# A graph network's second layer: sums added to the dense rows by VectorE and the rows transposed, instead of products with the identity

## The chip, the core and the metric

The kernel runs on one core of a Trainium2 chip. Its engines work side by side, each through its own queue in order, and wait for each other by semaphores: TensorE (PE: matrix products and transposes into the eight banks of PSUM), VectorE (DVE), ScalarE (ACT), GpSimd (POOL, which here issues the indirect DMAs) and SyncE (SP, which issues the plain DMAs). The metric is the device time of one execution in microseconds.

## The reference

Two blocks, each with a layer norm and a rectifier ahead and a residual sum behind. The first is a graph network of two layers over 100,000 nodes and 25,000 edges, the second a network of three layers on nodes, edge sums and a global vector.

```python
def layer(h, W, b, act):                       # first block, called twice
    fwd_neigh = _seg_mean(h[src], dst, deg_in, n)
    bwd_neigh = _seg_mean(h[dst], src, deg_out, n)
    return act(jnp.concatenate([h, fwd_neigh, bwd_neigh], axis=1) @ W + b)
h = layer(feat, W1, b1, jax.nn.relu)
h = layer(h, W2, b2, lambda x: x)
...
h = jnp.maximum(_layernorm(x, axis=-1), 0.0)
x = x + _L0_gnn_ref(h, src, dst, ...)
h = jnp.maximum(_layernorm(x, axis=-1), 0.0)
x = x + _L1_gnn_ref(h, edge_index, edge_attr_64, ...)
```

Only the product of the node's own row with the first third of W1 is needed for all nodes ("dense"); the means over neighbours touch the 50,000 ends of edges alone.

## The kernel before

The kernel has four stretches: a count of node degrees, the first layer for the ends of edges (its messages go by scatter-add into `sums1`, one row a node), the second layer's stage, and the network of three layers on blocks of 512 nodes.

The change is in the second layer's stage (`layer2` in each engine's program). It runs through 98 groups g. A group has two blocks of 512 nodes (i = 0 and 1, n = 2g + i), and 256 edges with their 512 ends. Buffers alternate by b = g mod 2; a block's buffer is q = 2b + i.

For a block: SyncE loads x rows (`normed`, c_x) and rows of `sums1` (`rows`, c_load). VectorE takes statistics (L1147, L1152), ScalarE the root of the variance (`root`, L796), VectorE 1/root and shift (L1161, L1163), ScalarE writes the normalised rows (`normalised`, L807, `resid`). TensorE transposes them into bank 3 (`x_transposes`, L1442), ScalarE rectifies them into `hx` (`hidden_x`, L817). Then `preactivations` forms, transposed, the product with W1 (L1454) and, in the same accumulation in bank 2, the sum rows as a product with the identity (L1455). ScalarE adds the bias and rectifies (`hidden`, L825, `hT`), TensorE multiplies by W2 into bank 4 (`node_products`, L1465), VectorE adds x (`node_rows`, L1172, `node_out`), SyncE stores the rows to `y1`.

For the edges: GpSimd gathers the ends' sum rows (L604), VectorE adds their dense rows (`end_sums`, L1141), TensorE transposes them into bank 0 (L1407), ScalarE rectifies (L778), TensorE multiplies by W2 (`end_products`, L1416), ScalarE scales to messages (L790). VectorE marks edges with the same node (`same_as`, L1134), for which TensorE spreads the keys over the partitions in bank 5 (`spread_keys`, L1398). TensorE sums messages of one node (`sums`, L1431), VectorE copies the sums out (L1190) and GpSimd scatters them into `node1` (L619), four DMAs a group, each group after the one before has landed.

The order on each engine is written out by hand in a `step(g, b, uses)`, which mixes group g with g + 1 (`ahead`) and g + 2, and `sweep` repeats it. In SyncE's step each load stands behind all those written ahead of it, with its own wait: for one step these are the two loads of sum rows, digits and dense end rows of group g + 2, then x of the first block, the store of `y1`, edge attributes, x of the second block and its store.

The only other part that the change touches is a semaphore at the start (`s_eps`), which says that a constant is written.

Of the kernel before, what the change touches and what calls it, by code (L numbers as in the profile page):

```python
# [24 lines left out]
P = 128  # L25
# [4 lines left out]
def gnn_kernel(nc, x, src, dst, edge_attr, W1, b1, W2, b2, u, w1, b1m, w2, b2m, w3, b3, out):  # L30
# [33 lines left out]
    with ExitStack() as ctx:  # L64
# [128 lines left out]
        s_b1c = sem("bias_columns_ready")  # L193
        s_eps = sem("eps_written")
        s_blank, s_filled = sem("blank_rows_ready"), sem("sums_filled_with_blank_rows")
# [28 lines left out]
        c_moments, c_spread = sem("c_stats_then_moments"), sem("c_spread")  # L224
        c_rstd, c_shift, c_normed = sem("c_rstd"), sem("c_shift"), sem("c_rows_normed")
        c_xT, c_hx, c_pre = sem("c_x_transposed"), sem("c_hx_copied"), sem("c_preactivations")
        c_hT, c_prod, c_out = sem("c_hT_copied"), sem("c_products"), sem("c_rows_out")
        e_load = [sem(f"e_rows_loaded{b}") for b in range(4)]
# [92 lines left out]
        def _(sp):  # L321
# [68 lines left out]
            def layer2():  # L390
# [35 lines left out]
                def load_sums(g, b, i):  # L426
                    if before(g, 2):

                        sp.wait_ge(c_pre, g * 2 + i - 3)
                    load_block(rows, sums1, g, b, i, c_load)  # L430
# [91 lines left out]
        def _(pool):  # L522
# [23 lines left out]

            pool.wait_ge(s_keys, 1)

# [117 lines left out]
        def _(act):  # L666
            act.wait_ge(s_keys, 1)
            act.wait_ge(s_eps, 1)

# [100 lines left out]
            def layer2():  # L770
# [28 lines left out]
                def normalised(g, b, i):  # L799
                    n, q = g * 2 + i, 2 * b + i  # L800
                    act.wait_ge(c_shift, n + 1)
                    if before(g, 2):

                        act.wait_ge(c_xT, n - 3)
                    hold(act)
                    for s in range(T):
                        last = act.activation(resid[:, q, s, :], normed[:, q, s, :], ACT.Identity,  # L807
                                              scale=rstd[:, q, s:s + 1], bias=shift[:, q, s:s + 1])
                    last.then_inc(c_normed, 1)
# [9 lines left out]
                def hidden(g, b, i):  # L819
                    n, q = g * 2 + i, 2 * b + i  # L820
                    act.wait_ge(c_pre, n + 1)
                    if before(g, 2):

                        act.wait_ge(c_prod, n - 3)
                    act.activation(hT[:, q].rearrange("p s f -> p (s f)"), bank[2][:], ACT.Relu, bias=b1col[:, 0:1]).then_inc(c_hT, 1)  # L825

                def step(g, b, uses):
                    follows, second = (not isinstance(g, int) or g + n < G for n in (1, 2))
                    hidden(g, b, 1)
                    if follows:  # L830
                        root(g + 1, 1 - b, 1)
                        hidden_x(g + 1, 1 - b, 0)
                        end_rows(g + 1, 1 - b)
                        normalised(g + 1, 1 - b, 1)
                        end_messages(g + 1, 1 - b)
                    if second:
                        root(g + 2, b, 0)
                    if follows:
                        hidden(g + 1, 1 - b, 0)
                        hidden_x(g + 1, 1 - b, 1)  # L840
                    if second:
                        normalised(g + 2, b, 0)
# [78 lines left out]
        def _(dve):  # L921
            dve.memset(eps[:], EPS).then_inc(s_eps, 1)
            dve.wait_ge(s_ids, 64)
# [203 lines left out]
            def layer2():  # L1127
# [27 lines left out]
                def shifts(g, b, i):  # L1155
                    n, q = g * 2 + i, 2 * b + i
                    dve.wait_ge(c_spread, n + 1)
                    if before(g, 2):

                        dve.wait_ge(c_normed, n - 3)  # L1160
                    dve.reciprocal(rstd[:, q, :], spread[:, q, :]).then_inc(c_rstd, 1)  # L1161
                    dve.wait_ge(c_rstd, n + 1)
                    dve.scalar_tensor_tensor(out=shift[:, q, :], in0=moments[:, q, :, 0], scalar=-1.0,  # L1163
                                             in1=rstd[:, q, :], op0=ALU.mult, op1=ALU.mult).then_inc(c_shift, 1)

                def node_rows(g, b, uses, i):
# [8 lines left out]
                def step(g, b, uses):  # L1175
# [6 lines left out]
                    if follows:  # L1182
                        end_sums(g + 1, 1 - b, uses + b)
                    node_rows(g, b, uses, 0)
                    if follows:
# [3 lines left out]
                    for c in range(2):  # L1189
                        last = dve.tensor_copy(summed[:, b, 2 * c:2 * c + 2, :],  # L1190
                                               bank[6 + c][:].rearrange("p (s f) -> p s f", s=2)[:, :, 0:ROW])
                    last.then_inc(c_copied, 1)
                    if second:
                        statistics(g + 2, b, uses + 1, 0)
# [11 lines left out]
                same_as(0, 0)  # L1206
                end_sums(0, 0, 1)
                sweep(dve, G // 2, lambda j: [step(j * 2 + b, b, j + 1) for b in range(2)])

# [64 lines left out]
        def _(pe):  # L1274
# [4 lines left out]
            last.then_inc(s_keysT, 1)  # L1279
            pe.wait_ge(s_keys, 1)  # L1280
            pe.wait_ge(s_w, 16 * 11)
# [110 lines left out]
            def layer2():  # L1392
# [42 lines left out]
                def x_transposes(g, b, i):  # L1435
                    n, q = g * 2 + i, 2 * b + i
                    pe.wait_ge(c_normed, n + 1)
                    if i == 1 or before(g, 1):

                        pe.wait_ge(c_hx, n)  # L1440
                    for s in range(T):
                        last = pe.transpose(bank[3][:, s * P:(s + 1) * P], resid[:, q, s, :], ident[:])  # L1442
                    last.then_inc(c_xT, 1)

                def preactivations(g, b, uses, i):
                    n, q = g * 2 + i, 2 * b + i
                    pe.wait_ge(c_load[q], 16 * uses)
                    pe.wait_ge(c_hx, n + 1)
                    if i == 1 or before(g, 1):

                        pe.wait_ge(c_hT, n)
                    for s in range(T):
                        o = bank[2][:, s * P:(s + 1) * P]
                        pe.matmul(o, W1s[:, 0, :], hx[:, i, s, :], start=True, stop=False)  # L1454
                        last = pe.matmul(o, rows[:, q, s, :], ident[:], start=False, stop=True)  # L1455
                    last.then_inc(c_pre, 1)

# [10 lines left out]
                def step(g, b, uses):  # L1468
                    follows = not isinstance(g, int) or g + 1 < G
                    ahead = (g + 1, 1 - b)  # L1470
                    node_products(g, b, 0)
                    if follows:
                        x_transposes(*ahead, 0)
                        end_transposes(*ahead)
                    sums(g, b, uses)
                    if follows:
                        end_products(*ahead)
                        preactivations(*ahead, uses + b, 0)
                        x_transposes(*ahead, 1)
                    node_products(g, b, 1)  # L1480
                    if follows:
                        spread_keys(*ahead, uses + b)
                        preactivations(*ahead, uses + b, 1)

# [4 lines left out]
                end_products(0, 0)  # L1489
                for i in range(2):  # L1490
                    preactivations(0, 0, 1, i)
                pe.wait_ge(s_b1c, 1)
# [108 lines left out]
```

## Time and profile before

| | |
|---|---|
| time, median of 3 runs | 4057.73 us (4050.68 to 4062.66) |
| profiled execution | 4057.3 us, its span 4055.7 us |
| busy: PE, DVE, ACT, POOL | 3648.1, 3170.1, 2299.7, 3009.2 us |
| granted TensorE clock, mean | 0.977 of 2.4 GHz |
| DMA moved | 742.05 MB, mean 183 GB/s |

What stands in brackets is the idle time of the engine ahead of it and what ended it; "issue" is a time in which the engine waited for nothing that the profile shows.

### The profile page before, as it was taken

To read this page: it belongs to the slowest core of one execution; us is meant where nothing else is said; L and a number is where in the kernel's file an instruction comes from. 1 tells how busy PE (TensorE), PEld (TensorE's weight loads), DVE (VectorE), ACT (ScalarE), POOL (GpSimd) and SP (SyncE) were. 2 spreads that over 40 slices of the span, in tenths; PEclk is the share of its full clock that TensorE was granted. 3 is DMA by queue.
4 is the path that set the end of the run, shared out by engine and by line. 5 is a ranking of instruction groups with operands and counts; after the bars stand their busy time and mean duration, and the time that the engine had idled before them with its cause. 6 is when DMAs were issued, how large, how long until landed. Compare 5 with 4: busy or idle time off the path is not lost.

```text
span 4055.7 us, 100111 instructions
## 1 busy us (share of the span) xinstructions
PE 3648.1 (90%) x25698; PEld 3199.8 (79%) x25698; DVE 3170.1 (78%) x11005; ACT 2299.7 (57%) x5788; POOL 3009.2 (74%) x2962
## 2 busy tenths in 40 slices
PE   8839888888886988988888888799999999999999
PEld 2228887878875888888888888688888888888888
DVE  8928888888885666666666666699999999999998
ACT  0014444444443655665665565477777777777776
POOL 7767888888886777888888788566666666666665
PEclk9969999999998999999999999899999999999999
DMA  7887777777775777887888788667777777677675
GB/s 265 297 280 187 180 179 178 182 180 182 180 181 134 197 197 194 203 201 200 204 200 201 196 203 203 134 159 159 157 160 157 159 159 158 160 157 159 158 159 121
DMA packets 818291, 742.05 MB, mean 183 GB/s; under 512 B 200412, under 2 KB 629864, under 8 KB 818250
## 3 DMA queue, kind: packets, MB, share of 16 engines
q1 hardware_dynamic: 637786, 522.82, 43.5%
q0 software_dynamic: 166208, 167.10, 27.4%
q10 hardware_dynamic: 14256, 51.65, 3.3%
q8 instruction: 17, 0.28, 0.0%
q14 instruction: 24, 0.20, 0.0%
HBM read 355.07 MB, written 334.83 MB: 170 GB/s over the span
## 4 chain that ended last, share of the span: by engine, by line
PE 41%; POOL 10%; DMA 7%; issue 7%; DVE 2%; SPq 1%; ACT 1%; POOLq 0%; ACTq 0%; DVEq 0%
PE bank L1546 9%; POOL node L619 6%; PE bank L1560 4%; PE bank L1559 4%; PE bank L1561 4%; POOL ends L604 4%; DMA normed<-in_x_dram 3%; DMA node<-summed,rep_index 3%; PE bank L1524 2%; PE bank L1517 2%; PE bank L1518 2%; PE bank L1519 2%; PE bank L1523 2%; PE bank L1533 2%; PE bank L1431 2%
## 5 line engine op out<-in xcount | busy, mean ns | idle before, releaser
L619 POOL DMA_INDIRECT node<-summed,rep_index x392 | 625.4, 1595 | 142.7 <-issue 118.1
L572 POOL DMA_INDIRECT sums<-summed,rep_index x392 | 621.8, 1586 | 140.3 <-issue 117.3
L650 POOL TENSOR_TENSOR resid<-node_out,b3s 128x128 f32<-128x128 f32 x784 | 336.3, 459 | 479.4 <-DVE rows L1268 476.0
L1218 DVE SCALAR_TENSOR_TENSOR z<-bank,bias,small 128x512 f32<-128x512 f32 x784 | 567.9, 744 | 67.6 <-ACT small L876 58.5
L876 ACT ACTIVATE small<-bank,bias_small 128x512 f32<-128x512 f32 x784 | 535.1, 683 | 106.8 <-PE bank L1561 59.7
L660 POOL TENSOR_TENSOR z_lo<-z,z_hi 128x512 fp32r<-128x512 f32 x392 | 496.2, 1286 | 10.2 <-ACT z_hi L907 10.2
L604 POOL DMA_INDIRECT ends<-sums,index x392 | 381.3, 973 | 121.8 <-issue 101.0
L1306 PE MATMUL bank<-upper,table 112*128 112x256 bf16 x2744 | 320.3, 275 | 84.5 <-DVE upper L1022 84.5
L1546 PE MATMUL bank<-w3s,z 128*128 128x128 f32 x3136 | 382.4, 275 | 3.1 <-DVE z L1218 3.1
L1454 PE MATMUL bank<-hx,W1s 128*128 128x128 f32 x1568 | 312.8, 282 | 63.5 <-ACT hx L817 61.8
L1546 PEld LDWEIGHTS bank<-w3s,z 128*128 128x128 f32 x3136 | 365.7, 192 | 4.0 <-DVE z L1218 4.0
L1306 PEld LDWEIGHTS bank<-upper,table 112*128 112x128 bf16 x2744 | 262.8, 99 | 133.1 <-DVE upper L1022 102.1
L807 ACT ACTIVATE resid<-normed,shift,rstd 128x128 f32<-128x128 f32 x784 | 321.3, 486 | 1.6 <-DVE shift L1163 1.6
L1559 PE MATMUL bank<-z_hi,w_hi 128*128 128x512 f32 x784 | 322.1, 411 | 0.0
L1431 PE MATMUL bank<-group_msg,same 128*128 128x192 f32 (+1 forms) x1960 | 316.5, 318 | 0.0
L1454 PEld LDWEIGHTS bank<-hx,W1s 128*128 128x128 f32 x1568 | 240.4, 194 | 93.5 <-issue 92.2
L1431 PEld LDWEIGHTS bank<-group_msg,same 128*128 128x128 f32 x1960 | 308.5, 197 | 0.0
L1455 PE MATMUL bank<-ident,rows 128*128 128x128 f32 x1568 | 306.6, 278 | 0.0
L1560 PE MATMUL bank<-z_lo,w_hi 128*128 128x512 f32 x784 | 306.2, 390 | 0.0
L1561 PE MATMUL bank<-z_hi,w_lo 128*128 128x512 f32 x784 | 305.8, 390 | 0.0
L796 ACT ACTIVATE spread<-moments,eps 128x4 f32<-128x4 f32 x196 | 58.3, 297 | 419.7 <-DVE moments L1152 410.7
L582 POOL DMA_INDIRECT picked<-in_x_dram,pick_at x196 | 198.0, 1010 | 70.6 <-issue 52.2
(152 smaller groups left out, 9470.0 us busy)
## 6 DMA issues: line engine op xcount, KB each, us to landing
node<-blank SPq DMA_DIRECT2D x98, 768.0 KB, 4.8
sums<-zeros ACTq DMA_DIRECT2D x98, 512.0 KB
normed<-in_x_dram SPq DMA_DIRECT2D x196, 256.0 KB, 2.9
rows<-sums SPq DMA_DIRECT2D x196, 256.0 KB, 4.7
y<-node_out SPq DMA_DIRECT2D x196, 256.0 KB
node_out<-node SPq DMA_DIRECT2D x196, 256.0 KB, 3.1
node_out<-y POOLq DMA_DIRECT2D x196, 256.0 KB, 4.1
a_parts<-a_pair SPq DMA_DIRECT2D x784, 64.0 KB, 2.5
```

The source lines that it names most:

```text
L572: pool.indirect_dma_start(sums1, bass.IndirectOffsetOnAxis(ap=rep_index[:, b, s:s + 1], axis=0), summed[:, b, s, 0:F], None, compute_op=AL ...
L604: pool.indirect_dma_start(ends[:, b, s, :], None, sums1, bass.IndirectOffsetOnAxis(ap=index[:, b, s:s + 1], axis=0))\
L619: pool.indirect_dma_start(node1, bass.IndirectOffsetOnAxis(ap=rep_index[:, b, s:s + 1], axis=0), summed[:, b, s, :], None, compute_op=ALU. ...
L660: pool.tensor_tensor(z1_lo[:, st.b % 2, m, :], z1[:, st.b % 2, m, :], z1_hi[:, st.b % 2, m, :].bitcast(F32), ALU.subtract).then_inc(e_z1lo, 1)
L876: act.activation(small[:, m, :], bank[first_bank + m][:], ACT.Identity, scale=SLOPE, bias=bias_small[:, m:m + 1]).then_inc(ready, 1)
L1218: dve.scalar_tensor_tensor(out=z[:, m, :], in0=bank[first_bank + m][:], scalar=bias[:, m:m + 1], in1=small[:, m, :], op0=ALU.add, op1=ALU. ...
L1306: last = pe.matmul(bank[2][:, c * EG:(c + 1) * EG], table[:, c, i, r, :], upper[:, b, r, c * EG:(c + 1) * EG], start=(r + i == 0), stop=(r ...
L1431: last = pe.matmul(o, same[:, b, j, i * P:(i + 1) * P], group_msg[:, b, j, 0:w], start=(j == 0), stop=(j == i))
L1454: pe.matmul(o, W1s[:, 0, :], hx[:, i, s, :], start=True, stop=False)
L1546: last = pe.matmul(bank[4][:, s * P:(s + 1) * P], z2[:, c, s * P:(s + 1) * P], w3s[:, c, :], start=(c == 0), stop=(c == HB - 1))
L1559: pe.matmul(bank[2 + m][:], w2_hi[:, c, cols], z1_hi[:, d, c, :], start=(c == 0), stop=False)
L1560: pe.matmul(bank[2 + m][:], w2_hi[:, c, cols], z1_lo[:, d, c, :], start=False, stop=False)
```

## The change

The sum rows are no longer multiplied by the identity in the accumulation in bank 2. `preactivations` now forms the product with W1 with nodes on the partitions (the stationary operand is `hx`, the moving one W1). VectorE adds that bank and the sum rows in place into `rows` (`dense_rows`, new), and TensorE transposes the result into bank 3 (`dense_transposes`, new), from which `hidden` reads. Bank 3 thus serves in turn the x rows of a group's two blocks and their added rows, and waits for `hx` and `hT` say so. SyncE's load of the next sum rows into the same buffer waits for the transposes instead of the product. `hidden_x` of the second block goes ahead of `hidden` of the first one on ScalarE. Two semaphores are merged into others.

```diff
                 def load_sums(g, b, i):
                     if before(g, 2):
 
-                        sp.wait_ge(c_pre, g * 2 + i - 3)
+                        sp.wait_ge(c_yT, g * 2 + i - 3)
...
                 def hidden(g, b, i):
                     n, q = g * 2 + i, 2 * b + i
-                    act.wait_ge(c_pre, n + 1)
+                    act.wait_ge(c_yT, n + 1)
...
-                    act.activation(hT[:, q].rearrange("p s f -> p (s f)"), bank[2][:], ACT.Relu, bias=b1col[:, 0:1]).then_inc(c_hT, 1)
+                    act.activation(hT[:, q].rearrange("p s f -> p (s f)"), bank[3][:], ACT.Relu, bias=b1col[:, 0:1]).then_inc(c_hT, 1)
...
                     if follows:
+                        hidden_x(g + 1, 1 - b, 1)
                         hidden(g + 1, 1 - b, 0)
-                        hidden_x(g + 1, 1 - b, 1)
...
+                def dense_rows(g, b, uses, i):
+                    q = 2 * b + i
+                    dve.wait_ge(c_load[q], 16 * uses)
+                    dve.wait_ge(c_pre, g * 2 + i + 1)
+                    dve.tensor_tensor(rows[:, q], bank[2][:].rearrange("p (t f) -> p t f", t=T), rows[:, q], ALU.add)\
+                        .then_inc(c_ysum, 1)
...
                     if follows:
                         end_sums(g + 1, 1 - b, uses + b)
+                    dense_rows(g, b, uses, 1)
                     node_rows(g, b, uses, 0)
...
                     last.then_inc(c_copied, 1)
+                    if follows:
+                        dense_rows(g + 1, 1 - b, uses + b, 0)
                     if second:
                         statistics(g + 2, b, uses + 1, 0)
...
                     pe.wait_ge(c_normed, n + 1)
-                    if i == 1 or before(g, 1):
+                    if i == 1:
 
                         pe.wait_ge(c_hx, n)
+                    elif before(g, 1):
+
+                        pe.wait_ge(c_hT, n)
                     for s in range(T):
                         last = pe.transpose(bank[3][:, s * P:(s + 1) * P], resid[:, q, s, :], ident[:])
                     last.then_inc(c_xT, 1)
 
-                def preactivations(g, b, uses, i):
-                    n, q = g * 2 + i, 2 * b + i
-                    pe.wait_ge(c_load[q], 16 * uses)
+                def preactivations(g, b, i):
+                    n = g * 2 + i
                     pe.wait_ge(c_hx, n + 1)
                     if i == 1 or before(g, 1):
 
+                        pe.wait_ge(c_ysum, n)
+                    for s in range(T):
+                        last = pe.matmul(bank[2][:, s * P:(s + 1) * P], hx[:, i, s, :], W1s[:, 0, :], start=True, stop=True)
+                    last.then_inc(c_pre, 1)
+
+                def dense_transposes(g, b, i):
+                    n, q = g * 2 + i, 2 * b + i
+                    pe.wait_ge(c_ysum, n + 1)
+                    if i == 1:
+
                         pe.wait_ge(c_hT, n)
+                    else:
+
+                        pe.wait_ge(c_hx, n + 2)
                     for s in range(T):
-                        o = bank[2][:, s * P:(s + 1) * P]
-                        pe.matmul(o, W1s[:, 0, :], hx[:, i, s, :], start=True, stop=False)
-                        last = pe.matmul(o, rows[:, q, s, :], ident[:], start=False, stop=True)
-                    last.then_inc(c_pre, 1)
+                        last = pe.transpose(bank[3][:, s * P:(s + 1) * P], rows[:, q, s, :], ident[:])
+                    last.then_inc(c_yT, 1)
...
                     node_products(g, b, 0)
+                    dense_transposes(g, b, 1)
                     if follows:
                         x_transposes(*ahead, 0)
                         end_transposes(*ahead)
                     sums(g, b, uses)
                     if follows:
                         end_products(*ahead)
-                        preactivations(*ahead, uses + b, 0)
+                        preactivations(*ahead, 0)
                         x_transposes(*ahead, 1)
                     node_products(g, b, 1)
                     if follows:
+                        dense_transposes(*ahead, 0)
                         spread_keys(*ahead, uses + b)
-                        preactivations(*ahead, uses + b, 1)
+                        preactivations(*ahead, 1)
```

TensorE's queue at the border of two steps, before (`bank2<-ident,rows` is the product with the identity, `bank3<-ident,resid` the x transposes, `bank0<-ident,ends` the end transposes):

```order
L1454 MATMUL bank2<-hx,W1s 128x128
L1455 MATMUL bank2<-ident,rows 128x128
L1465 MATMUL bank4<-W2s,hT 128x128 x4
L1442 MATMUL bank3<-ident,resid 128x128 x4
L1407 MATMUL bank0<-ident,ends 128x128 x4
L1431 MATMUL bank6<-group_msg,same 128x192 x3
```

and now, with other line numbers (`bank3<-ident,rows` are the new transposes):

```order
L1465 MATMUL bank2<-W1s,hx 128x128 x4
L1488 MATMUL bank4<-W2s,hT 128x128 x4
L1478 MATMUL bank3<-ident,rows 128x128 x4
L1455 MATMUL bank3<-ident,resid 128x128 x4
L1417 MATMUL bank0<-ident,ends 128x128 x4
L1441 MATMUL bank6<-group_msg,same 128x192 x3
```

The new transposes of a group's second block stand between the node products and the next x transposes, so ahead of the end transposes and the sums.

TensorE's queue in the later half of a step, before (`bank5<-digit_rows` spreads the keys):

```order
L1442 MATMUL bank3<-ident,resid 128x128 x4
L1465 MATMUL bank4<-W2s,hT 128x128 x4
L1398 MATMUL bank5<-digit_rows,places 128x512
L1454 MATMUL bank2<-hx,W1s 128x128
L1455 MATMUL bank2<-ident,rows 128x128
```

and now:

```order
L1426 MATMUL bank1<-W2s,endsT 128x128 x4
L1465 MATMUL bank2<-W1s,hx 128x128 x4
L1455 MATMUL bank3<-ident,resid 128x128 x4
L1488 MATMUL bank4<-W2s,hT 128x128 x4
L1478 MATMUL bank3<-ident,rows 128x128 x4
L1408 MATMUL bank5<-digit_rows,places 128x512
```

The transposes of the next group's first block stand directly ahead of the key spreading.

VectorE's queue from the copy of the sums on, before:

```order
L1190 COPY summed<-bank7 128x384
L1147 BN_STATS stats<-normed 128x6 x4
L1152 BN_AGGR moments<-stats 128x2 x4
L1161 RECIPROCAL rstd<-spread 128x4
L1163 SCALAR_TENSOR_TENSOR shift<-moments,rstd 128x4
L1172 TENSOR_TENSOR node_out<-bank4,normed 128x512
```

and now:

```order
L1197 COPY summed<-bank7 128x384
L1169 TENSOR_TENSOR rows<-bank2,rows 128x512
L1146 BN_STATS stats<-normed 128x6 x4
L1151 BN_AGGR moments<-stats 128x2 x4
L1160 RECIPROCAL rstd<-spread 128x4
L1162 SCALAR_TENSOR_TENSOR shift<-moments,rstd 128x4
L1178 TENSOR_TENSOR node_out<-bank4,normed 128x512
```

The addition of the next group's first block stands between the copy of the sums and the statistics of the group after it.

## Rows read from the trace of the kernel before

**Rows 1.** Timeline of GpSimd (start us, us, ...): first scatter of the first and last group.

```profile
1321.60 1.62 POOL L619 DMA_INDIRECT node<-summed,rep_index  x1 [8.70 <-DVE summed L1190]
...
2559.47 1.55 POOL L619 DMA_INDIRECT node<-summed,rep_index  x1 [2.85 <-DMA node<-summed,rep_index]
```

**Rows 2.** Busy time by window: columns PE, PEld, DVE, ACT, POOL, clock, DMA, GB/s.

```profile
1800.00:1900.00 100.00, 87.99 (x708) 83.94 (x707) 64.37 (x239) 60.74 (x160) 80.49 (x65) 1.00 0.81 203
```

**Rows 3.** Groups by line (busy us, mean ns | idle before, releasers): GpSimd's scatters and gathers.

```profile
L619 POOL DMA_INDIRECT node<-summed,rep_index x392 | 625.4, 1595 | 142.7 <-issue 118.1 <-DMA node<-summed,rep_index 15.8 <-DVE summed L1190 8.7
...
L604 POOL DMA_INDIRECT ends<-sums,index x392 | 381.3, 973 | 121.8 <-issue 101.0 <-DVE summed L1190 10.4 <-DMA node<-summed,rep_index 10.4
```

**Rows 4.** Waits of GpSimd in the stage: total us, times, longest us.

```profile
POOL ends L604 <- DVE summed L1190: 10.4, 34, 0.3
```

**Rows 5.** Timeline of TensorE, one step.

```profile
1839.73 0.66 PE L1407 MATMUL bank<-ident,ends 128*128 128x128 f32 x4 [1.56 <-DVE ends L1141]
1840.23 3.11 PE L1431 MATMUL bank<-group_msg,same 128*128 128x192 f32 x20
1843.17 1.06 PE L1416 MATMUL bank<-W2s,endsT 128*128 128x128 f32 x8
1844.07 0.39 PE L1454 MATMUL bank<-hx,W1s 128*128 128x128 f32 x2
...
1845.85 0.60 PE L1442 MATMUL bank<-ident,resid 128*128 128x128 f32 x4
1846.29 1.06 PE L1465 MATMUL bank<-W2s,hT 128*128 128x128 f32 x8
1847.18 0.38 PE L1398 MATMUL bank<-digit_rows,places 128*128 128x512 f16 x1
```

**Rows 6.** Timeline of VectorE in the same step.

```profile
1836.94 0.16 DVE L1180 TENSOR_SCALAR rep_index<-repkey 128x4 int32 x1
1838.98 0.69 DVE L1141 TENSOR_TENSOR ends<-ends,end_dense 128x512 f32<-128x512 f32 x1 [1.89 <-DMA ends<-sums,index]
1839.59 0.68 DVE L1172 TENSOR_TENSOR node_out<-bank,normed 128x512 f32<-128x512 f32 x1
1840.19 0.86 DVE L1147 BATCH_NORM_STATS2 stats<-normed 128x6 f32<-128x128 f32 x4
1841.21 0.38 DVE L1152 BATCH_NORM_AGGREGATE moments<-stats 128x2 f32<-128x6 f32 x4 [0.16 <-DVE stats L1147]
...
1847.38 0.69 DVE L1172 TENSOR_TENSOR node_out<-bank,normed 128x512 f32<-128x512 f32 x1 [0.85 <-PE bank L1465]
1847.99 1.92 DVE L1134 TENSOR_SCALAR same<-bank,keys 128x512 f32<-128x512 f32 x4
1849.83 0.44 DVE L1180 TENSOR_SCALAR rep_index<-repkey 128x4 int32 x1
```

**Rows 7.** Timeline of ScalarE in the same step.

```profile
1836.88 0.69 ACT L825 ACTIVATE hT<-bank,b1col 128x512 f32<-128x512 f32 x1 [0.63 <-PE bank L1455]
1841.63 0.30 ACT L796 ACTIVATE spread<-moments,eps 128x4 f32<-128x4 f32 x1 [4.06 <-DVE moments L1152]
1841.83 0.58 ACT L817 ACTIVATE hx<-bank 128x512 f32<-128x512 f32 x1
```

**Rows 8.** Timeline of SyncE's queue in the same step.

```profile
1836.45 0.92 SPq L395 DMA_DIRECT2D rows<-sums  x2
...
1838.02 0.34 SPq L406 DMA_DIRECT2D end_dense<-end_y  x1
```

**Rows 9.** The chain that ended last, in order of time: one x load.

```profile
1353.86 5.71 DMA normed<-in_x_dram
```

**Rows 10.** Timeline of TensorE around a long wait.

```profile
1904.31 0.65 PE L1407 MATMUL bank<-ident,ends 128*128 128x128 f32 x4 [2.61 <-DVE ends L1141]
1904.80 4.79 PE L1431 MATMUL bank<-group_msg,same 128*128 128x192 f32 x20
```

**Rows 11.** Busy time by window, columns as in rows 2, three microseconds of those sums.

```profile
1905.50:1908.50 3.00, 3.00 (x12) 3.00 (x11) 0.85 (x7) 2.29 (x7) 2.39 (x3) 0.50 1.01 220
```

More of the change, by code:

```diff
@@ L193, in gnn_kernel @@
         s_b1c = sem("bias_columns_ready")
-        s_eps = sem("eps_written")
         s_blank, s_filled = sem("blank_rows_ready"), sem("sums_filled_with_blank_rows")
@@ L224, in gnn_kernel @@
         c_moments, c_spread = sem("c_stats_then_moments"), sem("c_spread")
-        c_rstd, c_shift, c_normed = sem("c_rstd"), sem("c_shift"), sem("c_rows_normed")
+        c_shift, c_normed = sem("c_rstd_then_shift"), sem("c_rows_normed")
         c_xT, c_hx, c_pre = sem("c_x_transposed"), sem("c_hx_copied"), sem("c_preactivations")
+        c_ysum, c_yT = sem("c_dense_rows_added"), sem("c_dense_rows_transposed")
         c_hT, c_prod, c_out = sem("c_hT_copied"), sem("c_products"), sem("c_rows_out")
@@ L545, in _ @@
             pool.tensor_copy(places[:], placei[:]).then_inc(s_pool_const, 1)
-            pool.wait_ge(s_keys, 1)
+            pool.wait_ge(s_keys, 2)
             def layer1():
@@ L666, in _ @@
         def _(act):
-            act.wait_ge(s_keys, 1)
-            act.wait_ge(s_eps, 1)
+            act.wait_ge(s_keys, 2)
             def layer1():
@@ L800, in normalised @@
                     n, q = g * 2 + i, 2 * b + i
-                    act.wait_ge(c_shift, n + 1)
+                    act.wait_ge(c_shift, 2 * n + 2)
                     if before(g, 2):
@@ L921, in _ @@
         def _(dve):
-            dve.memset(eps[:], EPS).then_inc(s_eps, 1)
+            dve.memset(eps[:], EPS).then_inc(s_keys, 1)
             dve.wait_ge(s_ids, 64)
@@ L1160, in shifts @@
                         dve.wait_ge(c_normed, n - 3)
-                    dve.reciprocal(rstd[:, q, :], spread[:, q, :]).then_inc(c_rstd, 1)
-                    dve.wait_ge(c_rstd, n + 1)
+                    dve.reciprocal(rstd[:, q, :], spread[:, q, :]).then_inc(c_shift, 1)
+                    dve.wait_ge(c_shift, 2 * n + 1)
                     dve.scalar_tensor_tensor(out=shift[:, q, :], in0=moments[:, q, :, 0], scalar=-1.0,
                                              in1=rstd[:, q, :], op0=ALU.mult, op1=ALU.mult).then_inc(c_shift, 1)
+                def dense_rows(g, b, uses, i):
[4 more added lines that the diff above has]
+                        .then_inc(c_ysum, 1)
                 def node_rows(g, b, uses, i):
@@ L1207, in layer2 @@
                 end_sums(0, 0, 1)
+                dense_rows(0, 0, 1, 0)
                 sweep(dve, G // 2, lambda j: [step(j * 2 + b, b, j + 1) for b in range(2)])
@@ L1279, in _ @@
             last.then_inc(s_keysT, 1)
-            pe.wait_ge(s_keys, 1)
+            pe.wait_ge(s_keys, 2)
             pe.wait_ge(s_w, 16 * 11)
@@ L1489, in layer2 @@
                 end_products(0, 0)
-                for i in range(2):
-                    preactivations(0, 0, 1, i)
+                preactivations(0, 0, 0)
+                dense_transposes(0, 0, 0)
+                preactivations(0, 0, 1)
                 pe.wait_ge(s_b1c, 1)
```

## The prediction

> **What bounds the kernel now.** I first looked for the stretch that the change touches. The scatters of the second layer's stage begin at 1321.60 us, and the last group of four begins at 2559.47 us [rows 1]. There are 98 groups, so the 97 intervals take 1237.9 us, 12.76 us each. The stages before and after are left as they are; only waits of the stage and its opening can move.
>
> Inside a 100 us window of it TensorE is the busiest engine, 88.0%, GpSimd has 80.5%, VectorE 64.4%, ScalarE 60.7%, at a granted clock of 1.00 [rows 2]. Read as a ranking this says that TensorE is the bound and that work taken off it pays. The grouped lines say otherwise [rows 3]. GpSimd's scatters and gathers are 625.4 + 381.3 us busy. The time between one and the next is named "issue" for 118.1 + 101.0 us, and two smaller entries of the gathers, 10.4 and 10.4 us, are of the same kind: the view of waits has none of those longer than 0.3 us [rows 4]. Together 1246.6 us, or 12.72 us a step: the measured 12.76. So GpSimd issues indirect DMAs without a break. It truly waits only 15.8 us for an earlier scatter to land and 8.7 us before the first one. Everything else in a step, 12.7 us long, is hidden as long as it closes its own loop in less than that. The question is therefore not how busy an engine is but how long the longest loop through TensorE, VectorE and ScalarE becomes.
>
> **TensorE's relief.** Before, a block's four pairs of products take from 1844.07 to 1845.85, 1.78 us [rows 5]. Now there are four plain products, like the node products that go from 1846.29 to 1847.18 (0.89 us), and four transposes, 0.44 us from 1845.85 to 1846.29 [rows 5]. That is 0.45 us less in a block, 0.90 in a step, 88 us over 98 steps. As TensorE doesn't set the pace, I count it at nothing by itself; what it shortens in the new loop is in the sum below.
>
> **VectorE's addition.** 196 additions of a PSUM bank and 512 elements of rows. The nearest row is the addition that makes node_out, same shapes and kinds, 0.68 to 0.69 us [rows 6]: 1.4 us in a step. VectorE has a third of its time free, so as busy time this is hidden. As an item in a queue it isn't.
>
> **The new loop.** All engines work in order, so I follow one block's last addition until the next group's. Let add(g,1) start at 0. The hand-over between engines is 0.06 us from VectorE to TensorE (1838.98 + 0.69 to 1839.73) and 0.03 us from TensorE to VectorE (1846.29 + 1.06 to 1847.38) [rows 5, 6]; I use 0.03 for TensorE to ScalarE and 0.05 for ScalarE to TensorE.
> 1. The addition and its hand-over, 0.75, then the transposes of block (g,1), which wait for it: 0.66 + 0.03. ScalarE's hidden layer out of bank 3 [rows 7]: 0.69 + 0.05. Now 2.18. Until then bank 3 is taken, so the transposes of the next x rows wait, and behind them in TensorE's queue the end transposes and the group sums.
> 2. x transposes 0.44, end transposes 0.50, sums 2.94, end products 0.90 [rows 5]: the dense products of (g+1,0) start at 6.96. They take 1.06 + 0.03: add(g+1,0) starts at 8.05.
> 3. VectorE goes on to the statistics of (g+2,0) after 0.60, the aggregation 1.02 later, and the root on ScalarE 0.42 after that [rows 6, 7]: 10.09. The root holds ScalarE's queue before hx(g+1,1), which starts 0.20 later and takes 0.58 + 0.05: 10.92.
> 4. The transposes of (g+1,0) wait for that hx, as it frees bank 3. After 0.44 the keys are spread, 0.38 + 0.03 [rows 5]; VectorE's four comparisons then take 1.84, the copy of the index at most 0.16, the addition of the ends 0.61 [rows 6], and add(g+1,1) starts at 14.38.
>
> So a loop of 14.38 us closes in each step, 1.6 us more than GpSimd needs, without any DMA in it. Before, the hidden layer read bank 2, so bank 3 was never held for it, and the key spreading stood behind node products alone; there the same queues had no chain through sums, statistics and comparisons in one go.
>
> The first scatter comes later by the new addition, transposes and hidden layer that now stand ahead of the first sums: 0.75 + 0.69 + 0.74, about 2 us. The last interval has no statistics and no next gather to follow: sums 2.94, end products 0.90, products 0.89, x transposes 0.44, node products 0.89, transposes 0.44, key spreading 0.41, comparisons 1.84, index 0.16, addition 0.75, transposes 0.44 make 10.1. So 96 x 14.38 + 10.1 = 1390.6, less 1237.9 is 152.7, and 155 with the start.
>
> **The loads that move.** SyncE's load of sum rows for (g+2,1) waited for the old product and now waits for the transposes of (g,1), which end at 0.75 + 0.66 = 1.41. Behind it in SyncE's queue stand the digits, the end rows and the x load of (g+2,0), whose own condition, node_out (g,0), ends at 0.61 + 0.69 = 1.30. From two row loads to the end rows is 1.57 us, of which one load is 0.46, and the end rows take 0.34 [rows 8]: the x load leaves at about 2.9. A waited-for x load took 5.71 us in the chain [rows 9], so x is there at 8.6 and VectorE wants it at 8.65. I cost it at nothing; there is no cover left, and every microsecond by which it lands later costs 96 us.
>
> **The clock.** What TensorE's waits do to its clock can't be read for a program that hasn't run, so I bound it. After a wait of 1.56 us the sums took 3.11; after one of 2.61 they took 4.79 while the granted clock stood at 0.50, that is 1.2 GHz, though TensorE was by then busy in all of that stretch [rows 5, 10, 11]. In the new loop TensorE has done all that it can at 13.5 and waits until 15.13, works 0.66, and waits 0.77 again for the hidden layer: 2.4 us without work, broken in two, just ahead of the sums. Bounds: nothing, and 4.79 - 3.11 = 1.68 us in each step, 161 us over 96. It lies between the two rows, nearer to the longer wait in sum and to the shorter in its longest piece; I take a third, 0.56 us a step, 54 us.
>
> The profiled execution took 4057.3 us (its span 4055.7, and 1.6 around it), as good as the median of 4057.73. 4057.3 + 155 + 54 = 4266 us, slower by 5%.
>
> **Rivals.**
> - TensorE is the bound after all, and its 0.90 us a step come back: faster. For it: it is the busiest, and GpSimd does wait at times. Against: all that GpSimd waits inside the stage is 15.8 us [rows 3], so 4042 us is the most that can come of it.
> - The loop hides: no change, 4057 to 4060. It would need the sum of the eighteen pieces to be under 12.76, so 1.6 us of them must lie beside others. For it: VectorE, ScalarE and SyncE all wait a good deal now. Against: each piece waits for the one before it by a semaphore or by its queue; the sums alone are 2.94 and nothing in the list can pass them.
> - The clock falls in every step: 4057.3 + 155 + 161 = 4373 us. For it: the 2.61 us row [rows 10]. Against: that wait was unbroken, and 1.56 us did nothing. The Trainium skill, in TensorE: Matmul & The Clock Gate, section "What's actually happening", has the throttled state as the default which activity releases; by that rule alone a TensorE that works in bursts would be at the low level in every step, and the sum would be 4373, while by the row of 1.56 us it would be 4212.
> - The x loads land late as well: 1 us late is 4266 + 96 = 4362, 2 us is 4458. For it: no slack. Against: with a longer step the same bytes are spread over more time, and fewer loads stand directly ahead of x.
>
> **How the numbers follow.** The loop as summed, with a clock term between none and three quarters, 4150 to 4330 us: 0.72. Clock in every step: 0.11. Loads late by more than a microsecond: 0.06. Hidden: 0.06. Faster: 0.05. The low end, 4150, is a loop of 13.8 without a clock term, for hand-overs and ends of instructions that overlap more than I allow; the high end, 4375, takes in the clock rival. Outside lie the hidden and the faster case and most of the late loads. A difference under 0.3%, 12 us, can't be told from none here. Faster 0.05, within 0.06, slower 0.89.
>
> **What would show it.** Right: the start of one group's scatters to the next is 14 to 15.5 us, GpSimd's wait before them names VectorE's copy of the sums, TensorE waits for VectorE's new addition and for ScalarE's hidden layer, and the key spreading comes right behind the transposes that waited for hx. The clock term: the share of the groups' sums that take over 4 us. Wrong: GpSimd's idle stays at "issue"; or steps shorter than 13 us; or VectorE's largest wait is for the x load, which would put the loss into the loads.

## The result, and the profile after

The changed kernel takes 4336.81 us in the median of 10 runs, the one before 4057.43 us in the same rounds. The medians alone give a ratio of 1.0689; the comparison of all runs gives 1.0698, with a 95% interval from 1.0667 to 1.0729. The forecast was 4266 us, 4150 to 4375, slower.

The profiled execution is 4335.7 us, 278.4 more than the one of before. All of it lies in the second layer's stage. GpSimd's timeline (start us, us, line, idle before) has the first scatters, and the last two groups, at:

```profile
1323.00 1.62 POOL L619 DMA_INDIRECT node<-summed,rep_index  x1 [10.21 <-DVE summed L1197]
...
2828.59 1.55 POOL L619 DMA_INDIRECT node<-summed,rep_index  x1 [6.65 <-DVE summed L1197]
...
2838.72 1.55 POOL L619 DMA_INDIRECT node<-summed,rep_index  x1 [3.00 <-DVE summed L1197]
```

From the first to the last that is 1515.7 us, where it was 1237.9 [rows 1]: 277.8 more. The first scatter is 1.4 us later, the last interval 10.13 us long, and the 96 ahead of it are 15.68 us each on average, where the 97 of before took 12.76 [rows 1].

In the groups by line (busy us, mean ns | idle before, releasers) GpSimd's scatters and the statistics say who waits for whom now:

```profile
L619 POOL DMA_INDIRECT node<-summed,rep_index x392 | 623.6, 1591 | 423.9 <-DVE summed L1197 330.1 <-issue 93.8
...
L1146 DVE BATCH_NORM_STATS2 stats<-normed 128x6 f32<-128x128 f32 x784 | 168.4, 275 | 0.6 <-DMA normed<-in_x_dram 0.6
```

GpSimd's own work is the same as in [rows 3], 1.59 us a scatter. But before the scatters it now waits 330 us for VectorE's copy of the sums, where all its real waits were 24.5 us. The bound has gone from GpSimd's queue to a loop through the other engines. The x loads have no part in it: the statistics waited 0.6 us for them in the whole run.

The loop itself, in one step of the changed kernel. TensorE, VectorE, ScalarE (timelines; L1169 is the new addition, L1478 its transposes):

```profile
2005.41 0.66 PE L1478 MATMUL bank<-ident,rows 128*128 128x128 f32 x4 [1.65 <-DVE rows L1169]
2007.01 0.63 PE L1455 MATMUL bank<-ident,resid 128*128 128x128 f32 x4 [0.95 <-ACT hT L824]
2007.47 0.60 PE L1417 MATMUL bank<-ident,ends 128*128 128x128 f32 x4
2007.91 3.11 PE L1441 MATMUL bank<-group_msg,same 128*128 128x192 f32 x20
2010.86 1.06 PE L1426 MATMUL bank<-W2s,endsT 128*128 128x128 f32 x8
2011.75 1.06 PE L1465 MATMUL bank<-W1s,hx 128*128 128x128 f32 x8
...
2015.88 0.63 PE L1478 MATMUL bank<-ident,rows 128*128 128x128 f32 x4 [1.75 <-ACT hx L816]
2016.35 0.38 PE L1408 MATMUL bank<-digit_rows,places 128*128 128x512 f16 x1
...
2020.14 0.66 PE L1478 MATMUL bank<-ident,rows 128*128 128x128 f32 x4 [1.62 <-DVE rows L1169]
2021.67 0.78 PE L1455 MATMUL bank<-ident,resid 128*128 128x128 f32 x4 [0.87 <-ACT hT L824]
...
2023.09 4.26 PE L1441 MATMUL bank<-group_msg,same 128*128 128x192 f32 x20
```

```profile
2004.67 0.68 DVE L1169 TENSOR_TENSOR rows<-bank,rows 128x512 f32<-128x512 f32 x1
...
2012.92 0.69 DVE L1169 TENSOR_TENSOR rows<-bank,rows 128x512 f32<-128x512 f32 x1 [0.84 <-PE bank L1465]
2013.53 0.86 DVE L1146 BATCH_NORM_STATS2 stats<-normed 128x6 f32<-128x128 f32 x4
2014.54 0.38 DVE L1151 BATCH_NORM_AGGREGATE moments<-stats 128x2 f32<-128x6 f32 x4 [0.15 <-DVE stats L1146]
...
2016.89 1.93 DVE L1133 TENSOR_SCALAR same<-bank,keys 128x512 f32<-128x512 f32 x4 [0.52 <-PE bank L1408]
...
2019.41 0.68 DVE L1169 TENSOR_TENSOR rows<-bank,rows 128x512 f32<-128x512 f32 x1
```

```profile
2006.18 0.69 ACT L824 ACTIVATE hT<-bank,b1col 128x512 f32<-128x512 f32 x1 [2.16 <-PE bank L1478]
...
2014.96 0.30 ACT L795 ACTIVATE spread<-moments,eps 128x4 f32<-128x4 f32 x1 [1.66 <-DVE moments L1151]
2015.16 0.58 ACT L816 ACTIVATE hx<-bank 128x512 f32<-128x512 f32 x1
```

Read in order of time these are the forecast's eighteen pieces in the order forecast (the aggregation, the copy of the index and the addition of the ends lie between those shown): addition 2004.67, transposes 2005.41, hidden layer 2006.18, x transposes 2007.01, sums, end products, products 2011.75, addition 2012.92, statistics, root 2014.96, hx, transposes 2015.88, key spreading, comparisons 2016.89, addition 2019.41. That is 14.74 us, in a step whose sums took 3.11. In the next step TensorE waited no longer at the same places (1.62 and 0.87 us for 1.65 and 0.95), and its sums took 4.26. Leaving out the last, shorter one, the 39 steps whose sums took 3.11 us last 14.69 us on average, the 57 with slower sums 16.37: a step at the low clock costs 1.68 us more.

### The profile page after: what moved, and what is told of

The parts are those of the page before. It is cut to its first block, busy times and chain, and to the rows that moved or that the text cites. A ratio compares the mean times of both kernels' runs of the same rounds, so it can differ in the third digit from the quotient of the medians.

```text
span 4334.1 us, 98991 instructions
## 1 busy us (share of the span) xinstructions
PE 3664.8 (85%) x24914; PEld 3202.8 (74%) x24914; DVE 3281.7 (76%) x11201; ACT 2336.7 (54%) x5788; POOL 3004.5 (69%) x2962
## 4 chain that ended last, share of the span: by engine, by line
PE 53%; DVE 8%; issue 5%; ACT 3%; DVEq 1%; DMA 0%; POOL 0%; ACTq 0%; SPq 0%; POOLq 0%
PE bank L1441 8%; PE bank L1572 8%; PE bank L1586 4%; PE bank L1585 4%; PE bank L1587 4%; PE bank L1478 3%; PE bank L1465 2%; PE bank L1550 2%; PE bank L1543 2%; PE bank L1545 2%; PE bank L1544 2%; PE bank L1549 2%; PE bank L1426 2%; PE bank L1559 2%; DVE stats L1146 2%
## 5 line engine op out<-in xcount | busy, mean ns | idle before, releaser
L1478 PE MATMUL bank<-ident,rows 128*128 128x128 f32 x784 | 126.3, 284 | 325.4 <-ACT hx L816 167.4
L1197 DVE COPY summed<-bank 128x384 f32<-128x384 f32 x196 | 100.2, 553 | 382.2 <-PE bank L1441 382.2
L1441 PE MATMUL bank<-group_msg,same 128*128 128x192 f32 (+1 forms) x1960 | 370.2, 353 | 0.0
L1441 PEld LDWEIGHTS bank<-group_msg,same 128*128 128x128 f32 x1960 | 367.9, 226 | 0.0
L1478 PEld LDWEIGHTS bank<-ident,rows 128*128 128x128 f32 x784 | 82.5, 141 | 359.6 <-issue 182.9
L824 ACT ACTIVATE hT<-bank,b1col 128x512 f32<-128x512 f32 x196 | 134.7, 687 | 289.2 <-PE bank L1478 289.2
```

Of the source, the lines that this page charges most:

```text
L1441: last = pe.matmul(o, same[:, b, j, i * P:(i + 1) * P], group_msg[:, b, j, 0:w], start=(j == 0), stop=(j == i))
```

## The experiments

My theory: the loop through the queues sets the step; bank 3, the place of the root on ScalarE, that of the key spreading on TensorE and that of the addition on VectorE tie it together; and the waits that it leaves on TensorE bring the lower clock. Rivals: VectorE's added work as such; TensorE as the bound; the clock as a by-product.

The ratios are to the kernel before, measured again on the same chip (its medians there are 4060 to 4062 us). The step is the mean interval between scatters of one profiled execution, first to last over 97; "slow sums" are those of the 98 groups that took over 3.4 us. They show the low clock only where it falls on the sums. The edits are shown shortened.

| kernel | time us | ratio, interval | step us | slow sums |
|---|---|---|---|---|
| before | 4057.43 | 1 | 12.76 | 7 |
| after | 4336.81 | 1.0698 [1.0667, 1.0729] | 15.63 | 57 |
| e1 transposes in bank 2 | 4127.47 | 1.0157 [1.0140, 1.0173] | 13.41 | 0 |
| e2 key spreading ahead | 4224.96 | 1.0428 [1.0383, 1.0472] | 14.43 | 23 |
| e3 TensorE kept busy | 4253.51 | 1.0498 [1.0463, 1.0533] | 14.67 | 0 |
| e4 before, one more addition | 4070.54 | 1.0030 [1.0004, 1.0055] | 12.85 | 0 |
| e5 before, no identity products | 4062.69 | 1.0008 [0.9987, 1.0029] | 12.79 | 19 |
| e6 e1 and e2 | 4129.14 | 1.0160 [1.0143, 1.0177] | 13.43 | 2 |
| e7 e1, root and addition moved | 4055.85 | 1.0004 [0.9984, 1.0023] | 12.65 | 1 |
| e8 after, root later | 4471.93 | 1.1030 [1.0994, 1.1065] | 16.98 | 96 |
| e9 e8, TensorE kept busy | 4222.59 | 1.0399 [1.0382, 1.0416] | 14.39 | 0 |

**e1: another bank.** VectorE's addition empties bank 2, so the transposes can go there.

```diff
 x_transposes:      -  if i == 1: c_hx >= n; elif before(g, 1): c_hT >= n
                    +  if i == 1 or before(g, 1): c_hx >= n
 preactivations:    -  pe.wait_ge(c_ysum, n)
                    +  pe.wait_ge(c_hT, n)
 dense_transposes:  -  waits for c_hT or c_hx; pe.transpose(bank[3]...
                    +  pe.transpose(bank[2]...
 hidden:            -  bank[3]
                    +  bank[2]
```

> The changed kernel with one thing different: the new transposes go into bank 2, which VectorE's addition has just emptied, and the hidden layer reads it there; bank 3 serves the x rows alone again. Theory (a loop through the queues, tied together by bank 3): the x transposes no longer wait for the hidden layer and the transposes of the next block no longer wait for hx, so the step falls from 15.7 us to 13.0 to 13.4, with few waits of TensorE left ahead of the sums: 4080 to 4130 us. Rival (VectorE's added work and the longer way of a block as such, whatever the bank): 4300 us or more.

4127.47 us, as expected. TensorE's timeline of e1:

```profile
2010.84 1.91 PE L1479 MATMUL bank<-W2s,hT 128*128 128x128 f32 x8
...
2019.74 1.06 PE L1479 MATMUL bank<-W2s,hT 128*128 128x128 f32 x8
2020.63 0.60 PE L1469 MATMUL bank<-ident,rows 128*128 128x128 f32 x4
2021.07 0.38 PE L1408 MATMUL bank<-digit_rows,places 128*128 128x512 f16 x1
2023.12 1.13 PE L1462 MATMUL bank<-W1s,hx 128*128 128x128 f32 x8 [1.67 <-ACT hT L824]
```

The first block's transposes (L1469) and the keys come straight behind the node products; what waits for ScalarE now is the next block's products. Both additions on VectorE are still there, so three quarters of the loss were the shared bank and what it did to the queues, not the added work.

The quarter that is left isn't the loop alone. All sums were at full speed, but the low clock now falls on other work: the node products at 2010.84 took 1.91 us where those at 2019.74 took 1.06. Busy time by window (columns as in rows 2) and the statistics by line, in e1:

```profile
2000.00:2100.00 100.00, 81.65 (x599) 77.45 (x598) 65.42 (x234) 57.30 (x149) 75.79 (x60) 0.93 0.83 190
```

```profile
L1146 DVE BATCH_NORM_STATS2 stats<-normed 128x6 f32<-128x128 f32 x784 | 170.0, 280 | 25.3 <-DMA normed<-in_x_dram 24.5
```

In 30 of 94 steps (all but the first and the last two) TensorE's products and transposes took over 1 us longer in sum than the fastest of their kind; these steps last 14.0 us on average, the others 13.2. And the statistics waited 24.5 us for x loads. How the remaining 64 us divide between loop, clock and loads isn't shown further.

**e2: the key spreading one place ahead**, with bank 3 shared.

```diff
+                        spread_keys(*ahead, uses + b)
                         dense_transposes(*ahead, 0)
-                        spread_keys(*ahead, uses + b)
```

> The changed kernel with the key spreading one place ahead in TensorE's queue, before the transposes that wait for hx; bank 3 is shared as in the changed kernel. Theory: the comparisons then wait only for VectorE's own queue (root, 1/root, shift, node rows), which saves about 0.6 us of the loop in each of 96 steps: 4260 to 4290 us. Rival (the loop closes through bank 3 alone, the place of the key spreading is of no account): 4330 to 4340 us.

4224.96 us: the rival falls, but the gain was 112 us instead of the 47 to 77 expected. The median interval is 14.12 us, 0.62 under the loop of 14.74, which is the link as I sized it. The rest came through the clock: 23 groups of sums were slow instead of 57. TensorE's waits are shorter, as its timeline shows ahead of one of the slow groups:

```profile
2011.12 0.63 PE L1478 MATMUL bank<-ident,rows 128*128 128x128 f32 x4 [1.53 <-ACT hx L816]
...
2014.76 0.66 PE L1478 MATMUL bank<-ident,rows 128*128 128x128 f32 x4 [1.07 <-DVE rows L1169]
2016.36 0.63 PE L1455 MATMUL bank<-ident,resid 128*128 128x128 f32 x4 [0.95 <-ACT hT L824]
...
2017.42 4.62 PE L1441 MATMUL bank<-group_msg,same 128*128 128x192 f32 x20
```

**e3: TensorE kept busy in its waits**, by 13 products of a constant (`filler`) in each step, whose result nobody reads.

```diff
+    def idle_work(count):
+        for _ in range(count):
+            pe.matmul(bank[0][:], places[:], filler[:], start=True, stop=True)
...
     node_products(g, b, 0)
+    idle_work(5)
     dense_transposes(g, b, 1)
+    idle_work(3)
...
+    idle_work(5)
     dense_transposes(*ahead, 0)
```

> The changed kernel with 13 products of a constant added in each step, written to bank 0 where nobody reads them before they are overwritten: 5 ahead of the transposes of the second block, 3 behind them, 5 ahead of those of the first block, so in the three waits of TensorE. Theory: 57 of 98 groups of sums take over 3.4 us at the low clock, which costs about 0.9 us a step; with TensorE kept busy they take 3.1 us, the step goes to 14.7 to 14.9 us: 4240 to 4265 us. Rival (the clock is of no account, or the loop takes up what is gained): 4330 us; and if the products delay what stands behind them, more.

4253.51 us: doing more made it faster by 83 us. The rival that the clock is of no account falls. Busy time by window (columns as in rows 2), the changed kernel first, then e3:

```profile
2000.00:2100.00 100.00, 70.80 (x511) 66.79 (x511) 60.50 (x210) 51.53 (x128) 66.95 (x52) 0.95 0.72 164
```

```profile
2000.00:2100.00 100.00, 89.68 (x634) 73.44 (x634) 62.49 (x222) 54.26 (x136) 70.93 (x56) 1.00 0.75 172
```

The granted clock goes from 0.95 to 1.00, no sums are slow, and the step of 14.67 is that of the loop at 2.4 GHz. So the loss has two parts, about 187 us by the loop and about 90 us by the clock; the sums stand below.

**e4: VectorE's work alone, in the kernel before.**

```diff
+    dve.tensor_tensor(masked[:, 0, :], bank[4][:], normed[:, q].rearrange("p t f -> p (t f)"), ALU.add)
     dve.tensor_tensor(node_out[:, q], bank[4][:]..., normed[:, q], ALU.add).then_inc(c_out, 1)
```

> The kernel before with one more addition of the same shape on VectorE for each block, of bank 4 and the x rows into a tile that nobody reads, just ahead of node_out. Theory: VectorE's work as such is hidden behind GpSimd's 12.7 us a step: 4050 to 4070 us. Rival (the added 1.4 us of VectorE's time is what the change costs): 98 x 1.2 = 118 us more, 4175 us.

4070.54 us, 1.0030 [1.0004, 1.0055]: 12 us at the ratio, a tenth of what 196 additions take. Nearly all of VectorE's work hides behind GpSimd at this place in its queue, in a kernel whose loop is shorter than GpSimd's step.

**e5: TensorE's relief alone, in the kernel before.** This kernel leaves the sum rows out of the nodes' hidden layer, so its result is another one.

```diff
-    pe.matmul(o, W1s[:, 0, :], hx[:, i, s, :], start=True, stop=False)
-    last = pe.matmul(o, rows[:, q, s, :], ident[:], start=False, stop=True)
+    last = pe.matmul(o, W1s[:, 0, :], hx[:, i, s, :], start=True, stop=True)
```

> The kernel before without the products with the identity, so without the sum rows in the nodes' hidden layer; all waits and loads stay. TensorE has 1.78 us less to do in a step. Theory (GpSimd's 12.72 us set the step, TensorE is hidden): 4040 to 4060 us, as GpSimd waited 15.8 us in the stage. Rival (TensorE, 88% busy, is the bound and taking work off it pays): up to 98 x 1.78 = 174 us less, 3890 us.

4062.69 us, no change: 1.78 us of TensorE's work taken out of each step bought nothing. GpSimd's scatters in e5, by line:

```profile
L619 POOL DMA_INDIRECT node<-summed,rep_index x392 | 628.9, 1604 | 139.7 <-issue 118.9 <-DVE summed L1190 11.9 <-DMA node<-summed,rep_index 7.7
```

They stand one behind the other as in [rows 3]. The low clock doesn't explain the missing gain: 19 groups of sums ran slow, where it was 7, and GpSimd still had next to nothing to wait for. The busiest engine wasn't the bound.

**e6: bank 2 and the key spreading ahead**, the edits of e1 and e2 together.

> Transposes in bank 2 as in the run before and the key spreading one place ahead. Theory: with bank 2 the transposes ahead of the key spreading no longer wait for hx, so its place is of no account any more: 4115 to 4130 us as with bank 2 alone, though the same edit saved 112 us where bank 3 is shared. Rival (an early key spreading is worth something by itself): 4060 to 4080 us.

4129.14 us, the same as e1. An edit worth 112 us in the changed kernel is worth nothing where the transposes ahead of it don't wait.

**e7: bank 2 as in e1, and two places moved** (the root behind the hidden layer, the addition of the second block ahead of the comparisons).

```diff
+    hidden_x(g + 1, 1 - b, 1); hidden(g + 1, 1 - b, 0)
     root(g + 2, b, 0)
-    hidden_x(g + 1, 1 - b, 1); hidden(g + 1, 1 - b, 0)
     normalised(g + 2, b, 0)
...
-    dense_rows(g, b, uses, 1)
     node_rows(g, b, uses, 0)
...
     node_rows(g, b, uses, 1)
+    dense_rows(g + 1, 1 - b, uses + b, 1)
     same_as(g + 1, 1 - b)
```

> Transposes in bank 2, and two places moved: ScalarE's root behind hx and the hidden layer, and VectorE's addition of a group's second block ahead of the comparisons, right behind the node rows. Theory: the loop no longer passes through the addition and transposes ahead of the x transposes (0.9 us less) and is about 12.6 us, under GpSimd's 12.72, so nothing of the loss is left and nothing is gained: 4055 to 4080 us. Rival (the change costs something by itself, whatever the order): 4120 us as with bank 2 alone. Rival (TensorE's relief now pays): under 4040 us.

4055.85 us, 1.0004 [0.9984, 1.0023]: the whole loss is gone, with all of the change's arithmetic still in. GpSimd's scatters and gathers in e7, by line:

```profile
L619 POOL DMA_INDIRECT node<-summed,rep_index x392 | 620.7, 1583 | 139.7 <-issue 119.5 <-DVE summed L1195 19.3 <-DMA node<-summed,rep_index 1.0
L604 POOL DMA_INDIRECT ends<-sums,index x392 | 381.2, 972 | 121.7 <-issue 115.6 <-DMA node<-summed,rep_index 5.5 <-DVE summed L1195 0.6
```

GpSimd is back to "issue", and that is also why it isn't faster than before. The granted clock from 2000 to 2100 us is 1.00 and the statistics wait 3.0 us for x loads, so what e1 had left of loop, clock and loads went together. No run moves only one of the two places with bank 2, so their shares aren't shown.

**e8: the changed kernel with the root later**, by ScalarE's part of e7's edit alone.

> The changed kernel, bank 3 shared, with one place moved: ScalarE's root of the group after next behind hx and the hidden layer instead of ahead of them. Theory: hx, the transposes of the first block and the key spreading no longer wait for the statistics; the comparisons follow the node rows and the loop is about 14.3 us, with fewer and shorter waits of TensorE and so fewer sums at the low clock: 4200 to 4230 us. Rival (the root's place is of no account, bank 3 alone ties the loop): 4330 us.

A miss: 4471.93 us, 135 us slower than the changed kernel, where I expected 107 to 137 less. TensorE's timeline of e8:

```profile
2006.25 1.06 PE L1487 MATMUL bank<-W2s,hT 128*128 128x128 f32 x8
2007.19 0.63 PE L1477 MATMUL bank<-ident,rows 128*128 128x128 f32 x4
2007.66 0.38 PE L1407 MATMUL bank<-digit_rows,places 128*128 128x512 f16 x1
2007.87 1.06 PE L1464 MATMUL bank<-W1s,hx 128*128 128x128 f32 x8
2010.07 1.13 PE L1487 MATMUL bank<-W2s,hT 128*128 128x128 f32 x8 [1.14 <-DVE node_out L1177]
2013.08 1.12 PE L1477 MATMUL bank<-ident,rows 128*128 128x128 f32 x4 [1.88 <-DVE rows L1168]
2015.07 1.09 PE L1454 MATMUL bank<-ident,resid 128*128 128x128 f32 x4 [0.87 <-ACT hT L824]
2015.95 1.06 PE L1416 MATMUL bank<-ident,ends 128*128 128x128 f32 x4
2016.80 4.46 PE L1440 MATMUL bank<-group_msg,same 128*128 128x192 f32 x20
```

The link went as meant: the first block's transposes no longer wait. But TensorE's work moved together too, and so did its waits, 1.14, 1.88 and 0.87 us in a row ahead of the sums. 96 of 98 groups of sums were slow, and so were the transposes ahead of them (1.12, 1.09 and 1.06 us).

**e9: e8 with TensorE kept busy.** 4, 6 and 3 of e3's products ahead of and behind the first block's node products and behind the second block's transposes.

> The kernel with the root moved later, 4472 us, with 13 products of a constant added in each step into bank 0, which nobody reads before it is overwritten: 4 ahead of the first block's node products, 6 behind them, 3 behind the second block's transposes, so where TensorE waits in that kernel (1.14, 1.88 and 0.87 us in a row). Theory: moving the root did shorten the loop, to some 14.5 us by the durations at 2.4 GHz, but it put all of TensorE's waits into one place, and that brought the low clock into 95 of 98 groups of sums; with TensorE busy in them the sums take 3.1 us and the time is 4215 to 4240 us. Rival (the root's new place lengthens the loop itself, and the clock is a by-product): 4400 us or more.

4222.59 us, 249 less than e8. TensorE's timeline of e9 around the sums:

```profile
2011.26 0.63 PE L1456 MATMUL bank<-ident,resid 128*128 128x128 f32 x4 [0.30 <-ACT hT L826]
2011.73 0.60 PE L1418 MATMUL bank<-ident,ends 128*128 128x128 f32 x4
2012.16 3.11 PE L1442 MATMUL bank<-group_msg,same 128*128 128x192 f32 x20
```

Here these transposes take 0.63 and 0.60 us and no sums are slow. The same order of instructions at 2.4 GHz has a step of 14.39 us, less than e3's 14.67. So the root's place did shorten the loop a little, and the clock took more: 249 us in this order, about 90 in the changed kernel's.

## Why the prediction came out as it did

- **What bounds the kernel before.** Right: GpSimd's issue. e5 and e7 hold it from both sides.
- **TensorE's relief, counted at nothing.** Right (e5). Four plain products take 0.89 us now too.
- **VectorE's additions, hidden as work.** Right within 12 us (e4).
- **The loop.** Its path was right, piece by piece; e1, e2 and e7 each took out the pieces that the text names. Its size was short: 14.38 for 14.74. The pieces of work agree to 0.11 us in sum; the hand-overs didn't. I had rows for two (0.06 from VectorE to TensorE, 0.03 back) and took 0.03 and 0.05 for those with ScalarE without a row. In the step above they are 0.11 from TensorE to ScalarE (2005.41 + 0.66 to 2006.18), 0.14 back (2006.18 + 0.69 to 2007.01), 0.11 from the products to the addition, 0.14 from hx to the transposes, 0.16 from the key spreading to the comparisons: 0.47 us more than I took, of which the work gave 0.11 back. The 0.36 us left are 35 us in 96 steps. Why the hand-overs are longer than in [rows 5, 6] isn't shown.
- **The start and the last interval.** 1.4 us for about 2, and 10.13 for 10.1.
- **The loads that move, at nothing.** Right in the sum, but not as tight as I wrote: the statistics wait 0.6 us in all. With the shorter loop of e1 they wait 24.5 us.
- **The clock.** This is the term that was mis-sized: 54 us forecast, about 90 measured. 277.8 less 96 x 14.74 + 10.1 - 1237.9 = 187.2 leaves 90.6; e3 gives 81 by the ratios; 57 steps at 1.68 us more give 96. The price of a slow step came out as in the upper bound, 1.68 us, in part by luck: the bound stood for the sums alone, which make 1.15 us of it, and the rest lies ahead of them, as in the x transposes at 2021.67 (0.78 us for 0.63). The share was wrong: I took a third of that price for each step, a guess between the bounds, and 57 of 96 steps paid it in full. The mean step, 15.63 us, therefore lies outside the 14 to 15.5 that the forecast named as its sign. I also counted only two of TensorE's waits, 2.4 us. By my own sum there is a third: TensorE is through with the node products at 6.96 + 0.89 + 0.44 + 0.89 = 9.18 and waits for hx until 10.92. Measured it is 1.75 us (2015.88), the longest of the three, which make 4.35 us in the step above. Whether it is this wait that made the share larger isn't shown, as e3 fills all three.
- **The rivals.** Faster and hidden are out. The clock in every step, 4373 us, wasn't this kernel's case, but it is e8's. By the Trainium skill's rule (TensorE: Matmul & The Clock Gate, section "What's actually happening": throttled by default, released by activity), read as in the forecast, every step of both would be slow. The traces agree for e8, with 96 of 98 groups, and not for the changed kernel, with 57. What differs in the rows is that in e8 the three waits follow each other closely ahead of the sums, and that the longest is 1.88 us instead of 1.75; in sum they are shorter, 3.89 us against 4.35. Which of the two counts isn't shown.

## What to carry to other kernels

Where each engine runs a hand-written order, a cheap operation must be judged by what stands behind it in its queue and by which buffer it holds: find the longest closed loop over one step and compare it with the engine that sets the step. Here the same arithmetic costs 7% or nothing, by a bank, one place in ScalarE's queue and one in VectorE's. And the busiest engine isn't the bound when another one is seen to go from instruction to instruction without a real wait.

## What the runs showed of the hardware

That each wait of TensorE is short doesn't keep the clock up. In the step shown of the changed kernel the longest is 1.75 us, little more than the 1.56 us ahead of sums at full speed in [rows 5] and far less than the 2.61 us of [rows 10], and yet 57 groups of sums ran slow. In the step shown of e2 the longest is 1.53 us, and its sums took 4.62. Moved together (e8), waits of 1.14, 1.88 and 0.87 us cost 2.6 us a step against e9. Thirteen useless products in each step, put into the waits, gave back 83 us in one order and 249 us in the other.
